# Two float32r products for three bf16 ones, with a new layout, in a transformer layer on 8 cores

## The edit

- Every large operand is held as two float32r tensors, a first part and a second part that is worked out from the rounding of the first (factors 63/64 and 1/64), and a product is two float32r matmuls in place of three bf16 ones. Attention, U1 and V2, which were plain f32, take this form too.
- No weights are rewritten in DRAM. The raw f32 weights are loaded in chunks of 512 KB (128 x 1024 f32), three raw buffers deep, each time that they are used; ScalarE writes the first part and GpSimd the second, into six slots in SBUF.
- The Gram matrix is computed from its diagonal blocks to the right alone, in 12 pieces for a group of 512 rows, over all four chunks of rows in PSUM, and mirrored once at the end.
- Attention is done by heads on whole tiles of 512 tokens: the masked blocks and the state of the tile's start are added up in one PSUM bank, and the state is updated once for a tile.
- The residual and both layernorms are token-major, with `bn_stats` and a scalar for each row; normalized rows are transposed before the products that need them. The output is stored from there without transposes.
- Down is done in eight groups of four inner blocks, between the gate and up products, and added to the residual in SBUF. V of the next tile comes ahead of V1, K of the next tile between V1 and U2 steps, and Q of the next tile after V2.

```diff
-BF16 = mybir.dt.bfloat16
+F32R = mybir.dt.float32r
-SPLIT_NAMES = ["wq", "wk", "wv", "wo", "wg", "wu", "wd", "v1", "u2"]
+SIXTY4 = 1.0 / 64.0
+CW = 63.0 / 64.0
+SC = math.sqrt(63.0 / 64.0)
+NS = 6
+NR = 3
...
+PIECES = [(0, 0, 512), (0, 512, 1024), (1, 128, 576), (1, 576, 1024), (2, 256, 640), (2, 640, 1024),
+          (3, 384, 704), (3, 704, 1024), (4, 512, 1024), (5, 640, 1024), (6, 768, 1024), (7, 896, 1024)]
...
+        for g in range(NG + 1):
+            if g < NG:
+                for oc in range(g * 4, g * 4 + 4):
+                    columns("wg", (t,), oc, INTER, ("pe_gate", t, oc))
+                    columns("wu", (t,), oc, INTER, ("pe_up", t, oc))
+            if g > 0:
+                for half in range(2):
+                    for i in range(2):
+                        out.append((("wd", t, g - 1, half, i), "wd", ((g - 1) * 4 + i * 2) * 128 * D + half * 512,
+                                    [[D, 128], [128 * D, 2], [1, 512]], ("pe_down", t, g - 1, half, 3)))
...
-            def split_block(i):
-                nm, bkt = blocks[i]
-                off = bkt * 128 * 4096
-                s.wait_ge(*on("dma_block%d" % (i % 2), i))
-                if i >= 1:
-                    s.wait_ge(*on("dma_split_h", *(blocks[i - 1] if last_block[blocks[i - 1][0]] != i - 1 else blocks[i - 1][:1])))
-                    s.wait_ge(*on("split_lo", i - 1))
-                s.activation(sb["wb"][:, 0:4096], split_src(i), AF.Copy).then_inc(*up("split_hi", i))
-                key = (nm,) if i == last_block[nm] else (nm, bkt)
-                s.wait_ge(*on("split_hi", i))
-                s.dma_start(ap(dwh[nm], off, [[4096, 128], [1, 4096]]), sb["wb"][:, 0:4096]).then_inc(*up("dma_split_h", *key))
-                s.wait_ge(*on("split_lo", i))
-                s.dma_start(ap(dwl[nm], off, [[4096, 128], [1, 4096]]), sb["wb"][:, 4096:8192]).then_inc(*up("dma_split_l", *key))
...
-                gp.tensor_sub(sb["wb"][:, 4096:8192], split_src(i), sb["wb"][:, 0:4096]).then_inc(*up("split_lo", i))
...
+            def split_hi(n):
+                for j in range(at[0], min(n, NCH)):
+                    s.wait_ge(*on("dma_raw%d" % (j % NR), j))
+                    if j >= NS:
+                        s.wait_ge(*on(*CHUNKS[j - NS][4]))
+                    s.activation(cols(wr, (j % NS) * 2048, 1024), cols(raw, (j % NR) * 1024, 1024), AF.Copy,
+                                 scale=CW).then_inc(*up("w1", j))
+                at[0] = max(at[0], n)
...
+            def split_lo(n):
+                for j in range(at[0], min(n, NCH)):
+                    s, r = (j % NS) * 2048, (j % NR) * 1024
+                    gp.wait_ge(*on("w1", j))
+                    gp.tensor_sub(cols(wr, s + 1024, 1024), cols(raw, r, 1024), f32(wr, s, 1024)).then_inc(*up("w2", j))
+                at[0] = max(at[0], n)
...
-            def mm3(bank, triples):
-                n = 3 * len(triples)
-                k = 0
-                for (wh, wl, xh, xl) in triples:
-                    for (l, r) in ((wh, xh), (wh, xl), (wl, xh)):
-                        last = pe.matmul(ps[bank][:, :], l, r, start=k == 0, stop=k == n - 1)
-                        k += 1
-                return last
+            def product(out, left, lo, right, ro, n, first, last):
+                pe.matmul(out, cols(left, lo[0], 128), cols(right, ro[0], n), start=first, stop=False)
+                return pe.matmul(out, cols(left, lo[0] + lo[1], 128), cols(right, ro[0] + ro[1], n), start=False, stop=last)
...
+            def column_unit(bank, key, src, name, *event):
+                w = chunk(key)
+                for kc in range(KC):
+                    last = product(ps[bank][:, :], wr, (w + kc * 128, 1024), src, (kc * TT, 4096), TT, kc == 0, kc == KC - 1)
+                last.then_inc(*up(name, *event))
...
+            def second(dst, first, src, name, *event):
+                v.scalar_tensor_tensor(dst, first, -63.0, src, ALU.mult, ALU.add).then_inc(*up(name, *event))
...
-            for g in range(PREG):
-                for pair in range(2):
-                    pe.wait_ge(*on("pre_lo", g, pair * 2 + 1))
-                    banks_used = {}
-                    for kc in range(KC):
-                        for half in range(2):
-                            if half == 0 and kc >= 4:
-                                continue
-                            bank = (kc % 2) * 2 + half
-                            prior = {0: (kc - 2, half), 1: (kc - 2, half)}[half]
-                            if kc >= 2:
-                                pe.wait_ge(*on("gram_add", g, pair, *prior))
-                            elif g or pair:
-                                pe.wait_ge(*on("gram_add", *((g, 0) if pair else (g - 1, 1)), (6 if half else 2) + kc, half))
-                            tr = []
-                            for cc in range(2):
-                                b = (pair * 2 + cc) * 1024
-                                tr.append((sb["hhb"][:, b + kc * 128:b + (kc + 1) * 128],
-                                           sb["hhb"][:, 4096 + b + kc * 128:4096 + b + (kc + 1) * 128],
-                                           sb["hhb"][:, b + half * 512:b + half * 512 + 512],
-                                           sb["hhb"][:, 4096 + b + half * 512:4096 + b + half * 512 + 512]))
-                            mm3(bank, tr).then_inc(*up("gram_mm", g, pair, kc, half))
...
+            for g in range(NPG):
+                yb = (rq, rk)[g % 2]
+                for p, (kc, a, b) in enumerate(PIECES):
+                    n = g * NP + p
+                    if n >= 8:
+                        pe.wait_ge(*on("gram", n - 8))
+                    elif n >= 6:
+                        pe.wait_ge(*on("small", 7 - n))
+                    for c in range(CPT):
+                        if p == 0:
+                            pe.wait_ge(*on("y2", g, c))
+                        last = product(ps[n % 8][:, 0:b - a], yb, (c * 2048 + kc * 128, 1024), yb, (c * 2048 + a, 1024), b - a,
+                                       c == 0, c == CPT - 1)
...
-                            h = bg * 4 + j
-                            last = pe.matmul(ps[b0 + bg][:, j * 128:(j + 1) * 128],
-                                             aap(K_OFF + h * TT + i * 128, [[16384, 128], [1, 128]]),
-                                             aap(Q_OFF + h * TT + i * 128, [[16384, 128], [1, 128]]), start=True, stop=True)
...
+                        for bank, js in ((0, (0,)), (1, (1, 3)), (2, (2,))):
+                            if h > 0:
+                                pe.wait_ge(*on("a2", t, h - 1, bank))
+                            for j in js:
+                                at = 384 if j == 3 else 0
+                                n = TT - j * 128
+                                last = product(ps[bank][:, at:at + n], rk, (h * 1024 + j * 128, 512), rq, (h * 1024 + j * 128, 512), n, True, True)
+                            last.then_inc(*up("pe_a", t, h, bank))
...
+                        product(ps[bank][:, :], rh, (sp_at + o * 128, 1024), rq, (o * 1024, 512), TT, True, False)
+                        for j in range(CPT):
+                            pe.wait_ge(*on("a2", t, o, (0, 1, 2, 1)[j]))
+                            last = product(ps[bank][:, j * 128:TT], rv, (j * 2048 + o * 128, 1024),
+                                           rh, (a_at[o % 2] + (0, 512, 1024, 896)[j], 1280), TT - j * 128, False, j == CPT - 1)
+                        last.then_inc(*up("pe_o", t, o))
...
+                            for j in range(CPT):
+                                last = product(ps[5][:, 0:128], rh, (kt_at + j * 128, 512), rv, (j * 2048 + o * 128, 1024), 128,
+                                               j == 0, j == CPT - 1)
+                            last.then_inc(*up("pe_state", t, o))
...
+                def gate_up(oc, a, n, done):
+                    for (nm, bank, name) in (("wg", oc % 2, "pe_gate"), ("wu", 2 + oc % 2, "pe_up")):
+                        w = chunk((nm, t, oc))
+                        if oc >= 2:
+                            pe.wait_ge(*on("silu" if nm == "wg" else "m2", t, oc - 2))
+                        for kc in range(KC):
+                            last = product(ps[bank][:, a:a + n], wr, (w + kc * 128, 1024), rk, (kc * TT + a, 4096), n, kc == 0, kc == KC - 1)
+                        if done:
+                            last.then_inc(*up(name, t, oc))
...
+                for g in range(NG):
+                    for oc in range(max(2, g * 4), g * 4 + 4):
+                        gate_up(oc, 0, TT, True)
+                    if g > 0:
+                        down(g - 1)
...
+                        s.wait_ge(*on("pe_gate", t, oc))
+                        if oc >= 2:
+                            s.wait_ge(*on("m", t, oc - 2))
```

(183 more changed lines are left out.)

1668 lines of the change are left out of this document (810 added, 858 removed).

## The computation

```python
def rmsnorm(x, w, eps=EPS):
    return x * jax.lax.rsqrt(jnp.mean(x * x, axis=-1, keepdims=True) + eps) * w
# x: (2, 8192, 1024) float32; 8 heads of 128; chunks of 128 tokens
h = rmsnorm(x, attn_norm_w)
q, k, v = h @ Wq, h @ Wk, h @ Wv
# per head, over the chunks in order:
#   attn = where(causal, qb @ kb.T, 0); o = attn @ vb + qb @ S; S = S + kb.T @ vb
a = x + rmsnorm(o, attn_out_norm_w) @ Wo
h = rmsnorm(a, mlp_norm_w)
a = a + silu(h @ Wgate) * (h @ Wup) @ Wdown        # 1024 -> 4096 -> 1024
x = layernorm(x + a)
ffn = gelu((x @ U1) @ V1 + b1) @ U2 @ V2 + b2      # 1024 -> 256 -> 4096 -> 256 -> 1024
y = layernorm(x + ffn)
```

## Baseline

| | us |
|---|---|
| measured, median of 3 | 5013.42 |
| measured, lowest and highest | 5009.42, 5055.97 |
| span of the profiled execution, slowest core | 5008.8 |
| spans of the eight cores | 4995.0 to 5008.8 |
| TensorE busy | 4048.2 (81%) |
| VectorE busy | 1505.4 (30%) |
| ScalarE busy | 821.2 (16%) |
| GpSimd busy | 295.5 (6%) |

### Profiler output for the unedited kernel

One profiled execution on the slowest core, in us unless ns is written; L12 is line 12 of the kernel. 1 busy time (PEld: TensorE's weight loads), 2 busy tenths in 40 slices (PEclk: granted clock), 3 DMA queues, 4 the chain that ended last, 5 costly groups with the idle time before them and its releaser, 6 DMA issues.

```text
span 5008.8 us, 48600 instructions; the slowest of 8 cores (4995.0 to 5008.8 us)
## 1 busy us (share of the span) xinstructions
PE 4048.2 (81%) x18698; PEld 1974.2 (39%) x18698; DVE 1505.4 (30%) x2164; ACT 821.2 (16%) x1085; POOL 295.5 (6%) x65
## 2 busy tenths in 40 slices
PE   4543544889799997778999988789998887999987
PEld 1221211765444443344444433534443335444433
DVE  4343443322322114233221142422213314222034
ACT  2222222100211004101110031111100401111013
POOL 1323333100000000000000000000000000000000
PEclk7776767999899998898999988889998988999988
DMA  5545546321333442213335412133353221333631
GB/s 176 210 173 205 202 163 223 118 85 55 89 102 104 89 76 76 76 55 89 102 103 95 95 60 68 52 99 101 101 95 82 76 68 51 84 101 84 108 77 51
DMA packets 688420, 515.93 MB, mean 103 GB/s; under 512 B 272905, under 2 KB 654913, under 8 KB 674370
## 3 DMA queue, kind: packets, MB, share of 16 engines
q1 hardware_dynamic: 675522, 428.94, 31.8%
q10 hardware_dynamic: 10368, 75.50, 3.6%
q0 software_dynamic: 2304, 8.39, 0.4%
HBM read 428.90 MB, written 83.89 MB: 102 GB/s over the span
## 4 chain that ended last, share of the span: by engine, by line
PE 70%; DVE 9%; DMA 7%; POOL 6%; ACT 4%; issue 4%; DVEq 0%; ACTq 0%; SPq 0%; POOLq 0%
PE ps L355 57%; POOL wb L339 6%; PE ps L628 3%; PE ps L474 2%; DMA l_wd<-wb 1%; DMA l_wg<-wb 1%; DVE on_ L782 1%; DMA l_wu<-wb 1%; PE ps L636 1%; PE ps L591 1%; DVE rq L771 1%; DMA wa<-l_wd 1%; DVE ta L746 1%; ACT wb L978 1%; DVE tb L689 1%
## 5 line engine op out<-in xcount | busy, mean ns | idle before, releaser
L355 PE MATMUL ps<-hhb,wa 128*128 128x512 bf16 x3840 | 860.1, 382 | 0.0
L355 PE MATMUL ps<-hhb,wb 128*128 128x512 bf16 x3840 | 859.7, 382 | 0.0
L355 PE MATMUL ps<-hhb 128*128 128x512 bf16 x1728 | 427.0, 414 | 469.0 <-DVE hhb L787 409.8
L355 PEld LDWEIGHTS ps<-hhb,wa 128*128 128x128 bf16 x3840 | 377.8, 98 | 458.9 <-issue 12.0
L355 PEld LDWEIGHTS ps<-hhb,wb 128*128 128x128 bf16 x3840 | 377.5, 98 | 458.7 <-issue 11.6
L355 PE MATMUL ps<-A,wa 128*128 128x512 bf16 x1920 | 434.1, 389 | 50.5 <-DMA wa<-l_wd 30.8
L355 PEld LDWEIGHTS ps<-hhb 128*128 128x128 bf16 x1728 | 179.2, 105 | 716.4 <-issue 559.2
L355 PE MATMUL ps<-A,wb 128*128 128x512 bf16 x1920 | 417.7, 379 | 0.0
L355 PEld LDWEIGHTS ps<-A,wa 128*128 128x128 bf16 x1920 | 191.2, 100 | 291.1 <-issue 75.9
L355 PEld LDWEIGHTS ps<-A,wb 128*128 128x128 bf16 x1920 | 187.8, 98 | 226.6
L875 DVE TENSOR_TENSOR ta<-ps,rrep 128x512 f32<-128x512 f32 x128 | 88.6, 692 | 565.5 <-PE ps L355 565.5
(11 more groups left out here) (161 smaller groups left out, 3227.3 us busy)
## 6 DMA issues: line engine op xcount, KB each, us to landing
stage<-xin SPq DMA_DIRECT2D x64, 512.0 KB, 18.4
wa<-h_wg SPq DMA_DIRECT2D x64, 512.0 KB, 4.1
wa<-l_wg SPq DMA_DIRECT2D x64, 512.0 KB, 5.3
wb<-h_wu SPq DMA_DIRECT2D x64, 512.0 KB, 4.1
wb<-l_wu SPq DMA_DIRECT2D x64, 512.0 KB, 5.3
wa<-h_wd SPq DMA_DIRECT2D x16, 1024.0 KB, 6.8
wa<-l_wd SPq DMA_DIRECT2D x16, 1024.0 KB, 11.0
wb<-h_wd SPq DMA_DIRECT2D x16, 1024.0 KB, 6.8
```

What stands on the lines that cost most here:

```text
L355: last = pe.matmul(ps[bank][:, :], l, r, start=k == 0, stop=k == n - 1)
```

## A guess before measuring

It took TensorE to set the time outside the start: 2373 us for 10,592 float32r products, 300 us for attention, transposes and narrow products, and 360 us idle, about 3030 us, range 2890 to 3300.

## Timing with the edit

The edit saved 38.7% of the run time.

| | before | after |
|---|---|---|
| measured, median | 5034.69 us | 3079.15 us |
| measured, lowest | 5009.42 us | 3076.05 us |
| span of the profiled execution | 5008.8 us | 3074.5 us |
| TensorE busy | 4048.2 us (81%) | 2776.9 us (90%) |
| VectorE busy | 1505.4 us | 1155.2 us |

The ratio of the two is 0.6129, with a 95% interval of 0.6086 to 0.6172.

A forecast was written before the change was run, and what follows sets the result against it.

The forecast's parts named there:

- one of its three terms: Whole kernel: 10,592 float32r products of 512 columns at 0.224 us each, 2373 us.
- the other two: Whole kernel: 300 us for attention, transposes and narrow products, and 360 us of idle time.
- The price of a float32r product: Products of 512 columns: one pass at the bf16 pitch of 224 ns, an f32 weight load fitting within 117 ns.
- The way to slower: All large products: float32r takes two passes, 437 ns a product, about 5290 us; slower by over 1% given 0.03.
- The sum: Whole kernel: 2373 us of products, 300 us of attention, transposes and narrow products, 360 us idle; about 3030 us.
- the first term: Whole kernel: 10,592 products of 512 columns, 864 of them Gram, at 0.224 us each, 2373 us.
- Idle time: 100 us at the start and around the state, 65 us a tile in attention and at the norms, 360 in all.
- The start: Gram stage: some 17 us of TensorE a group, twelve about 220 us; first tile begins near 470 us.
- The 17 us of TensorE for a group: Gram stage: with half the Gram blocks gone, a group needs some 17 us of TensorE, twelve about 220 us.
- Splitting at each use: Weight loads: some 2.8 us a 512 KB chunk with three raw buffers, under TensorE's 3.5 us, with little margin.
- VectorE's extra operations: Gate and up: VectorE's extra 0.69 us per half-product hides under 6.9 us of gate and up.
- The old start: First 820 us: TensorE busy for 380 us at clock 0.73, behind normalization, Gram adds and rewriting weights as bf16 pairs.

## Review

### Why the prediction was right

The change took the kernel from 5009 to 3075 us (spans). Its main cause is that TensorE, which bounds nearly all of the kernel behind the start, has two passes for each large product in place of three. Leaving the third bf16 product out of the kernel before, and nothing else, took 974 of the 1934 us. A third float32r product put into the changed kernel cost some 1160 us. The rest is in two parts. Taking the reading and splitting of weights at the start out as well saved another 333 us (223 us when done alone). The remaining 627 us between that kernel and the changed one are all the rest of the change, the new layout above all: 335 us ahead of the first attention, 90 of them by the half Gram matrix (the first state product came that much later when the full one was put back), and 292 us in the tiles, where over three tile steps TensorE's idle time fell from 361 to 157 us and its busy time by 16 us only. Apart from the half Gram matrix this part was not taken to pieces: it holds the norms and attention in their new form, the plain f32 products of attention, U1 and V2 turned into float32r ones, the splitting of weights at each use, and the stores of bf16 pairs, which only the changed kernel is without.

The forecast of 3030 us came within 1.6%, and partly by luck: one of its three terms was 149 us too small, the other two were 107 us too large together, and one cause of idle time, in the stage of V1 and U2, was not in it.

Point by point:

- **The price of a float32r product.** The prediction had no row for it, and took one pass at 224 ns, the mean of a bf16 one, since an f32 weight load fitted under it. One pass was right: in a gate/up stretch at granted clock 1.00, with TensorE never idle, the step is 227 ns. It isn't quite free: bf16 took 215 ns in such a stretch, and the weight loads show 192 ns in place of 98. The Trainium skill, page "TensorE: Matmul & The Clock Gate", section "Weight-path perf modes — Fast Weight Load (FWL) and DoubleRow", says that the fast load is on for 128 weights of a type other than FP32. The trace agrees with it for float32r, if the type counts as FP32 there: its loads took about as long as the plain f32 ones before (192 ns, against 190 to 198).
- **The way to slower**, two passes for float32r and 5290 us, is ruled out by the same number.
- **The sum.** It was 2373 us for 10,592 float32r products of 512 columns (narrower ones counted by their columns), 300 us for attention, transposes and narrow products, and 360 us idle. The products with weights kept TensorE busy for the 2322.9 us of the line below (columns: TensorE, weight loads, ScalarE, GpSimd, for instructions on `wr` alone). 128 narrow ones among them, at 0.21 us, are 27 us of it. With 226 us of Gram products the first term came to some 2522 us, or 238 ns a product in place of 224; this is the term most mis-sized, by +149 us. Of the 14 ns, 3 are the step at full clock. The rest is in stretches at a lower granted clock (0.94 in the Gram stage, 0.88 from 272 to 503 us, 0.97 over the tiles) and in products narrower than 512 columns. Everything else came to 2776.9 - 2522 = 255 us in place of 300. Idle time was 297.6 us in place of 360: 87 us ahead of the first attention (100 predicted) and 211 us in the four tiles (260 predicted). The errors of +149, -45 and -62 us leave 3075 against 3033 us.

```profile
0.00:3074.50 3074.50, 2322.90 (x10112) 1907.75 (x10112) 633.02 (x608) 1463.66 (x608) 0.95 0.42 124
```

- **The start.** The first tile was to begin near 470 us and began at 503. The Gram stage took 267 us (from 23.8 to 290.8) in place of 220, a step of 22 us a group. The 17 us of TensorE for a group were right: the last group, which waited for nothing, took 17.1 us. What was missing is the loads of x: there ScalarE waited 122.2 us in total for them, they are 41% of the chain of work that ended last from 20 to 272 us, and TensorE was busy for 207 of these 252 us. With the full matrix, at some 29 us of TensorE a group, TensorE was not idle for a whole stretch of 90 us, so at that step the loads no longer paced it.
- **Splitting at each use.** The prediction put loading and splitting at 2.8 us a chunk of 512 KB, under the 3.5 us in which TensorE uses one. Its own terms (4.1 us of transfer, 1 us on ScalarE and 1.99 us on GpSimd, over three buffers) give 7.1/3 = 2.4 us, and the measured ones (4.2, 1.05 and 2.42 us) 2.6 us, so the comparison stands. In a gate/up stretch GpSimd was busy for 129 of 200 us and VectorE for 64, with TensorE never idle, so VectorE's extra operations were hidden there as predicted. GpSimd has 2% of the chain that ended last. But the splits do reach the path, through ScalarE's order, which the prediction didn't have. In the stage of V1 and U2 of each of the first three tiles TensorE stands still eight times, for 3.4 us in the mean: 81 us in all, the largest single piece of the 297.6 us idle. The prediction placed a tile's idle time in attention and at the norms. The list of waits has these 81 us under VectorE, which came last; the timeline (start us, us, what, idle before and who ended it) shows what was ahead of it:

```profile
1023.44 2.00 ACT L705 ACTIVATE wr<-raw 128x1024 fp32r<-128x1024 f32 x2 [3.65 <-PE ps L359]
...
1025.35 1.80 ACT L956 ACTIVATE ps<-ps,b1c 128x512 f32<-128x512 f32 x3
1026.09 0.69 DVE L1264 TENSOR_SCALAR rq<-ps 128x512 fp32r<-128x512 f32 x1 [5.52 <-ACT ps L956]
1026.89 0.69 DVE L986 SCALAR_TENSOR_TENSOR rq<-rq,ps 128x512 fp32r<-128x512 f32 x1
...
1027.72 0.47 PE L358 MATMUL ps<-rq,wr 128*128 128x512 f32 x1 [3.48 <-DVE rq L986]
```

ScalarE idles for 3.65 us until TensorE is done with a chunk of weights whose slot the next split needs, and splits two chunks (L705). Only then come three gelus (L956), one right behind the other, and VectorE's two operations for the first of them, which U2 waits for. By the order of the products, V1 was done for that first one at about 1020.5 us, some 5 us before its gelu. From 1028.2 to 1030.4 us, right behind the wait, the granted clock is 0.56 and a product takes 0.43 us. No run put the gelus ahead of the splits, so what that would bring stays open.

- **The old start.** The prediction put it down to normalization, Gram adds and rewriting together. That was right and unsized: the rewriting alone was worth 223 us, and with it gone and two products left in place of three a group still took 46 us ((577.7 - 20)/12), in a chain of turns between VectorE, ScalarE and TensorE. Having VectorE prepare each pair of chunks right behind the adds of the pair before moved that by next to nothing (a span of 3696 against 3701 us).

### What to carry to other kernels

Where a stretch shows the matrix engine never idle, count its passes first: here 4608 bf16 products outside the Gram stage were worth 974 us, 211 ns each at a step of 215, and a third product in the new layout cost some 1160 of the 1248 us that it kept TensorE busy. Work that a kernel does once to make later loads handy (weights rewritten in DRAM) is not free: it cost 223 us at the start here. Doing it anew at every use kept GpSimd busy for 1603 us in place of 296, and nearly all of that was hidden; the two were not tried against each other with all else the same. Look at what stands ahead, on its own engine, of an operation that the bottleneck waits for: here gelus that could have started stood behind a split that waited for its slot, though ScalarE is busy for 42% of the time only. A stage in which no engine is full can be paced by a chain of turns; in the one here a new order of the same turns gave nothing, so there is the length of the chain to shorten.

### What the hardware showed beyond what was expected

The price of a float32r product falls with its columns down to about 256, and little below. The timeline of the changed kernel in attention (start us, us, engine and instruction) shows it:

```profile
560.03 0.40 PE L358 MATMUL ps<-rh,rv 128*128 128x512 f32 x1
560.27 0.40 PE L359 MATMUL ps<-rh,rv 128*128 128x512 f32 x1
560.50 0.33 PE L358 MATMUL ps<-rh,rv 128*128 128x384 f32 x1
560.67 0.34 PE L359 MATMUL ps<-rh,rv 128*128 128x384 f32 x1
560.85 0.29 PE L358 MATMUL ps<-rh,rv 128*128 128x256 f32 x1
560.98 0.28 PE L359 MATMUL ps<-rh,rv 128*128 128x256 f32 x1
561.09 0.23 PE L358 MATMUL ps<-rh,rv 128*128 128x128 f32 x1
561.16 0.27 PE L359 MATMUL ps<-rh,rv 128*128 128x128 f32 x1
561.27 0.28 PE L358 MATMUL ps<-rv,rh 128*128 128x128 f32 x1
561.38 0.28 PE L359 MATMUL ps<-rv,rh 128*128 128x128 f32 x1
...
```

The steps are 0.23 to 0.24 us for 512 columns, 0.17 to 0.18 for 384, 0.11 to 0.13 for 256, and for 128 columns first 0.07 and then 0.11, where each product loads new weights. The Trainium skill, page "TensorE: Matmul & The Clock Gate", section "LDWEIGHTS (loading the stationary operand)", gives the time of a weight load as the number of its columns over 1.2, in ns, which is 107 for 128. The trace agrees with it as the step of a run of narrow products, 110 ns; the first one behind wider products is shorter. The record of a single load shows 0.19 us here, and such records overlap.

GpSimd's subtraction took 2.40 us for 1024 float32r columns (median of 608) in this kernel, and 7.95/4 = 1.99 us for as many bf16 ones before. No run tells whether that comes from the output's type, from the work of VectorE beside it, or from the shorter instruction.
